# Query and key parts laid out as dimension, head, query in DRAM, and six stack slots filled by three transfers

## The chip, the cores and the metric

One core of one Trainium2 chip. The metric is the device time of one execution in microseconds (us), the median over several runs. The core has TensorE (PE; its weight loads are PEld), VectorE (DVE), ScalarE (ACT), GpSimd (POOL), and SyncE (SP), whose only work here is to issue DMAs. DMAs issued from SP, ACT and POOL run on 16 DMA engines.

## The reference, cut to what matters

Two transformer layers on x of [8 batches, 256 tokens, 256]. Each layer is a cross attention (queries from the normalised x, keys and values from a context of the same shape) and a mixture of experts. There are 16 heads of 16 dimensions. Layer 0 is dense and masked:

```
qh = proj(q, Wq, bq); kh = proj(k, Wk, bk); vh = proj(v, Wv, bv)
score = einsum('bhnd,bhmd->bhnm', qh, kh)
score = where(mask, -1e9, score); attn = softmax(score)
x = einsum('bhnm,bhmd->bhnd', attn, vh)
```

Layer 1 does the same by blocks of 64 keys, with a softmax within each block and a sum over repeated blocks ("sparse" in the code). Layer 0's mixture has 4 experts with gelu, layer 1's has 8 experts with relu, the best 2 of them mixed.

## The kernel before, in words

The program runs five phases: setup, dense attention, mixture 0, sparse attention, mixture 1. Both attentions are the function `attention`; `sparse` tells them apart.

An attention goes through 8 batches in rounds. In round i TensorE makes the transposed scores (`scores_k`, line 1050) and the outputs of batch i, the plain scores of batch i+1 (`scores_q`, line 1027) for the row maxima that VectorE takes (line 801), and the projections of batch i+2. The order is written by hand, head by head: `number` (line 304) says how many heads of the next batch's plain scores stand at each of the 16 steps of a round.

Scores are made in bf16 with float32 accuracy by splitting. A projected query or key, qf or kf, is split by ScalarE, VectorE and (sparse only) GpSimd into three bf16 parts: high, middle and low (`high`, `middle`, `rest`, `low`). They stand in `parts[n]` of [128, 3, 2, 256], n = 0 for the query, 1 for the key; a partition is one of 128 (head, dimension) pairs of a tile, two tiles make the 16 heads. One matmul over 96 rows sums the six products that matter, so each of `qs[p]` and `ks[p]` of [128, 16, 256] has six slots of 16 rows, one row for a dimension, with all heads and tokens along it. Slot s holds part Q_PART[s] of the query and K_PART[s] of the key (lines 36 and 37). Going from (head, dimension) on partitions to dimension on partitions is done through DRAM, by SP's queue alone:

- `store_parts(b)` (line 358) waits until both halves of the stack of batch b-1 have landed (lines 361 and 362), then for each of query and key until its parts are ready, and stores it with one transfer of 384 KB into `parts_dram` of [2, 3, 256, 256], rows of 512 bytes (line 365). ScalarE's `high` of the next batch waits until the store has landed (line 574).
- `stack(b, p, half)` (line 367) waits for the store and fills eight heads of the query's six slots and then of the key's six, one transfer of 64 KB for a slot (line 376). `scores_q` waits for the lower half ahead of head 0 and for the upper half ahead of head 8 (lines 1030 and 1032).
- `max_rows(b, p)` (line 379) copies the maxima, split in two, into rows 96 and up of the query's stack; `scores_k` waits for them.

SP's order in a round i (line 449): load the context of batch i+2, upper half of the stack of batch i+1, stores and lower half of batch i+2, maxima of batch i+1. At the start of an attention it is (line 423 on): key store of batch 0, the key's stack with all heads at once, query store, both halves of the query's stack (`store_part`, `stack_first`), rows of constants, stores and lower half of batch 1. In the dense attention a 1 KB store of the keys that no query sees (line 442) comes behind that; ScalarE waits for it (line 684) before it goes on with the mask's copies (line 652), which TensorE needs. In the sparse attention 1 MB of the mixture's results is fetched (line 434) between the first stack and batch 1's stores.

## Time and profile before

| | |
|---|---|
| median of 3 runs | 1026.71 us (1021.74 to 1027.05) |
| the profiled execution | 1022.73 us |
| its span, first to last instruction | 1021.0 us |
| mean granted TensorE clock | 0.896 of full speed |
| PE, DVE, ACT, POOL busy | 81%, 63%, 45%, 42% of the span |
| dense attention | from about 15 to 300 us |
| sparse attention | from about 515 to 770 us |
| DMA packets | 127715, 95.10 MB, of them 15994 under 512 B |

Times in the trace count from the first instruction. A timeline row has start, duration, engine, line, operation and its tiles, and in brackets the idle time before it and what ended that. SPq and ACTq are the queues from which DMAs are issued: their duration is that of the issue, not of the transfer. A row with x6 or x12 stands for so many instructions of one kind in a row, and its duration is that of all of them. In the view of the DMA queues a stretch is cut into 40 slices, each digit the busy share of the 16 engines in tenths; a queue has its packets, its MB and its share, which is the time that its packets took as a share of 16 engines over the stretch.

### The profile page before, as it was taken

Reading aid. Unit: us, or ns where it says so; the run is one execution under the profiler, and the core shown is the slowest. Engines: PE = TensorE matmul, PEld = TensorE weight load, DVE = VectorE, ACT = ScalarE, POOL = GpSimd, SP = SyncE. Lnnn points to the kernel's source line nnn. Section 1 sums busy time; section 2 is a strip of 40 time slices with the busy share of each in tenths; the row PEclk is TensorE's granted clock in tenths of the full one; section 3 lists DMA queues with packets and bytes.
Section 4 is the critical chain, followed back from the end, with each engine's and each line's share of the span. In section 5 each row is a group of like instructions: output and inputs, shape, how many; then the busy total and the mean of one; then the engine's idle time right before and its main releaser. Section 6 shows DMA issues by size and latency. Waiting matters only on the chain. (4 is left out here: it accounts for less than half of the span.)

```text
span 1021.0 us, 19967 instructions
## 1 busy us (share of the span) xinstructions
PE 831.7 (81%) x6406; PEld 628.1 (62%) x6407; DVE 645.3 (63%) x1350; ACT 457.2 (45%) x763; POOL 424.6 (42%) x412
## 2 busy tenths in 40 slices
PE   5448999999984869999955899999885639999954
PEld 4326656566542859999832566666553639999941
DVE  5456688887733632222258799999976756656657
ACT  4254434444341344444241666666562225555522
POOL 2104676656783022222121355556453015555522
PEclk9678999999997579999975999999997559999987
DMA  6604445445412201111066555554311202222235
GB/s 170 136 23 124 106 105 143 110 126 116 120 43 69 97 27 42 32 41 32 22 119 170 134 137 131 139 142 137 100 45 53 83 22 68 70 70 72 70 113 169
DMA packets 127715, 95.10 MB, mean 93 GB/s; under 512 B 15994, under 2 KB 120607, under 8 KB 127520
## 3 DMA queue, kind: packets, MB, share of 16 engines
q1 hardware_dynamic: 104976, 58.75, 23.3%
q10 hardware_dynamic: 17104, 20.25, 6.0%
q0 software_dynamic: 5568, 15.25, 5.0%
q8 instruction: 37, 0.61, 0.3%
q14 instruction: 30, 0.25, 0.1%
HBM read 66.88 MB, written 26.50 MB: 91 GB/s over the span
## 5 line engine op out<-in xcount | busy, mean ns | idle before, releaser
L719 ACT ACTIVATE a_pt<-ps 128x512 f32<-128x512 f32 x256 | 144.9, 598 | 162.5 <-PE ps L1059 146.0
L477 POOL TENSOR_TENSOR a_pt<-a_pt,a_counts 128x512 int32<-128x512 int32 x128 | 163.8, 1303 | 120.7 <-ACT a_pt L719 120.0
L801 DVE TENSOR_REDUCE a_m<-ps 128x2 f32<-128x512 f32 (+1 forms) x256 | 164.6, 680 | 53.7 <-PE ps L1039 35.7
L1036 PE MATMUL ps<-a_ks,a_qs 96*128 96x256 bf16 x512 | 115.1, 294 | 46.2 <-DVE a_m L801 21.8
L1839 PE MATMUL ps<-f_xsT,f_w 128*128 128x128 f32 x1232 | 150.8, 279 | 0.0
L1839 PEld LDWEIGHTS ps<-f_xsT,f_w 128*128 128x128 f32 x1232 | 146.2, 196 | 0.1
L1869 PE MATMUL ps<-w,f_hT 128*128 x616 | 142.8, 380 | 2.1 <-DVE f_y L1676 1.3
L1869 PEld LDWEIGHTS ps<-w,f_hT 128*128 128x128 f32 x616 | 112.6, 190 | 15.8 <-issue 2.9
L1649 DVE TENSOR_TENSOR f_hT<-ps,f_b 128x512 f32<-128x512 f32 (+1 forms) x58 | 50.2, 866 | 111.0 <-PE ps L1839 109.9
L830 DVE RECIPROCAL a_sums<-a_sums 128x128 f32<-128x128 f32 x128 | 112.8, 919 | 6.4 <-ACT a_out L606 6.4
L1059 PE MATMUL ps<-a_qs,a_ks 99*128 99x256 bf16 (+1 forms) x512 | 94.9, 277 | 18.3 <-ACT a_pt L719 11.0
L1036 PEld LDWEIGHTS ps<-a_ks,a_qs 96*128 96x128 bf16 x512 | 47.1, 101 | 94.5 <-DVE a_m L801 49.6
L1423 POOL DMA_INDIRECT f_xs<-normed,f_source x58 | 59.3, 1023 | 106.9 <-DVE f_source L1642 83.9
L1487 ACT COPY f_w<-w 128x1024 f32 (+1 forms) x58 | 76.6, 1325 | 26.7 <-issue 16.6
L1498 ACT ACTIVATE f_hT<-f_hT 128x512 f32<-128x512 f32 (+1 forms) x58 | 44.7, 770 | 88.8 <-DVE f_hT L1649 88.8
L1059 PEld LDWEIGHTS ps<-a_qs,a_ks 99*128 99x128 bf16 (+1 forms) x512 | 44.5, 99 | 52.6 <-ACT a_pt L719 22.8
L1086 PE MATMUL ps<-a_pt,a_vz 128*32 128x256 f32 x1024 | 70.9, 396 | 5.3 <-POOL a_pt L477 4.0
L1086 PE MATMUL ps<-a_pt,den_ones 128*32 128x256 f32 x1024 | 69.5, 390 | 0.0
L1039 PE MATMUL ps<-floor,identb 128*128 128x256 bf16 (+1 forms) x256 | 67.2, 291 | 0.0
L1438 POOL DMA_INDIRECT results<-f_y,f_target x39 | 40.1, 1027 | 57.4 <-DVE f_y L1676 57.4
L1438 POOL DMA_INDIRECT results<-y_carried,f_target x19 | 18.7, 986 | 104.3 <-DVE y_carried L1678 104.3
L485 POOL TENSOR_TENSOR a_sums<-a_sums,a_times 128x256 f32<-128x256 f32 x32 | 23.2, 726 | 91.9 <-DVE a_sums L830 91.7
(286 smaller groups left out, 1264.4 us busy)
## 6 DMA issues: line engine op xcount, KB each, us to landing
w<-in_L_ffn_W ACTq DMA_DIRECT2D x32, 512.0 KB, 4.1
parts<-a_parts SPq DMA_DIRECT2D x32, 384.0 KB, 3.0
a_qs<-parts SPq DMA_DIRECT2D x192, 64.0 KB, 2.8
a_ks<-parts SPq DMA_DIRECT2D x168, 64.0 KB, 2.9
normed<-f_xn SPq DMA_DIRECT2D x8, 512.0 KB, 3.3
w<-results SPq DMA_DIRECT2D x10, 256.0 KB, 6.5
ctx<-in_ctx SPq DMA_DIRECT2D x8, 256.0 KB, 3.3
ctx_carried<-in_ctx SPq DMA_DIRECT2D x8, 256.0 KB, 4.2
```

Source lines behind the costliest of these rows:

```text
L477: nc.gpsimd.tensor_tensor(bits, bits, counts[p][:, :], ALU.mult).then_inc(s["p"], 1)
L719: nc.scalar.activation(pt[:, n % PB, :], ps_st[:, n % 2, :], ACT.Exp).then_inc(s["p" if sparse else "exp"], 1)
L801: nc.vector.tensor_reduce(dst, src, AX.X, ALU.max).then_inc(s["max"], 1)
L830: nc.vector.reciprocal(quarter, quarter).then_inc(s["rec"], 1)
L1036: op = nc.tensor.matmul(ps_s[:, n % 2, t * S:(t + 1) * S], qs[p][0:SROWS, head(n), t * P:(t + 1) * P], ks[p][0:SROWS, head(n), :], start=T ...
L1039: op = nc.tensor.matmul(ps_s[:, n % 2, t * S:(t + 1) * S], c.identb[:, :], c.floor[:, bass.ds(QT * b + t, 1), :].rearrange("p o k -> p (o ...
L1059: op = nc.tensor.matmul(ps_st[:, n % 2, t * S:(t + 1) * S], ks[p][0:KROWS, head(n), t * P:(t + 1) * P], qs[p][0:KROWS, head(n), :], start= ...
L1086: op = nc.tensor.matmul(out, lhs, rhs, start=start, stop=stop, tile_position=(0, 32 * g), skip_group_check=not sparse)
L1423: nc.gpsimd.indirect_dma_start(out=xs[q][:, :], out_offset=None, in_=xn_dram[:, :], in_offset=bass.IndirectOffsetOnAxis(ap=source[:, j:j + ...
L1487: nc.scalar.copy(w1[p][:, :], c.w1[:, bass.ds(e * (KT * F), KT * F)]).then_inc(s["w1"], 1)
L1839: op = nc.tensor.matmul(ps_h[p][:, f * P:(f + 1) * P], w1[p][:, k * F + f * P:k * F + (f + 1) * P], xsT[p][:, k, :], start=k == 0, stop=k ...
L1869: op = nc.tensor.matmul(ps_y, hT[p][:, f, :], c.w2[:, bass.ds(e * (FT * D) + f * D, D)], start=f == 0, stop=f == FT - 1)
```

## The change

The parts stand in DRAM as [2, 3, dimension, head, token]. A store is three transfers, one for each part, of 128 KB; its DRAM side is walked head, (dimension, tile), token. The slots are ordered anew: the query's are 0 0 0 1 1 2 and the key's 0 1 2 0 1 0, which pairs the same parts. A half of the stack is three transfers for the query and three for the key: three slots, two slots, one slot. The key's read parts 0 to 2, 0 to 1 and 0, that is 48, 32 and 16 rows; the query's read one part three times, twice and once, by a repeated first dimension. With eight heads a row is 4 KB in a run in DRAM and in the stack, with all heads 8 KB. Waits count 48 for a store where they counted 16, and 48 for each query or key of a half where they counted 96.

```diff
--- before.py
+++ after.py
@@ -33,8 +33,7 @@
 BLOCK = 64
 NBLK = S // BLOCK
 SLOTS = 6
-Q_PART = (0, 0, 1, 0, 2, 1)
-K_PART = (0, 1, 0, 2, 0, 1)
+RUNS = ((0, 0, 3), (3, 1, 2), (5, 2, 1))
 SROWS = SLOTS * DK
 ROUNDS = H // 4
 NEG = float(2 ** 30)
@@ -70,6 +69,25 @@
 
 class Core:
     pass
+
+
+def store_rows(eng, c, n, parts):
+
+
+    for a in range(3):
+        yield eng.dma_start(c.parts_dram[n, a].rearrange("d (t h) q -> h d t q", t=KT), parts[:, a])
+
+
+def stack_rows(eng, c, n, dst, heads):
+
+
+    for first, part, count in RUNS:
+        rows = dst[first * DK:(first + count) * DK, heads, :]
+        if n:
+            yield eng.dma_start(rows, c.parts_dram[1, 0:count, :, heads, :].rearrange("s d h q -> (s d) h q"))
+        else:
+            one = c.parts_dram[0, part, :, heads, :].unsqueeze(0)
+            yield eng.dma_start(rows, one.broadcast_to([count] + list(one.shape)[1:]))
 
 
 def sems(nc, prefix, names):
@@ -298,7 +316,7 @@
         M0, M1 = c.ps[:, 6, :], c.ps[:, 7, :]
         def stacked(b):
 
-            return 2 * SLOTS * 16 * b - SLOTS * 16
+            return 2 * len(RUNS) * 16 * b - len(RUNS) * 16
 
 
         number = (2, 2, 1, 0, 2, 0, 2, 2, 3, 2) if sparse else (4, 2, 0, 2, 3, 0, 2, 0, 2, 1)
@@ -362,19 +380,19 @@
                     sp.wait_ge(s["stack_hi"], left)
                 for n, (split, stored) in enumerate((("q_parts", "q_sent"), ("k_parts", "k_sent"))):
                     sp.wait_ge(s[split], ready)
-                    sp.dma_start(c.parts_dram[n].rearrange("a (t p) q -> p a t q", p=P), parts[n][:, :, :, :]).then_inc(s[stored], 16)
+                    for dma in store_rows(sp, c, n, parts[n]):
+                        dma.then_inc(s[stored], 16)
 
             def stack(b, p, half):
 
-                read, sent = counts(H * (b - 2) + (half + 1) * H // 2, 16 * (b + 1))
+                read, sent = counts(H * (b - 2) + (half + 1) * H // 2, 48 * (b + 1))
                 heads, done = slice(half * H // 2, (half + 1) * H // 2), s["stack_hi" if half else "stack_lo"]
                 if later(b, 2):
                     sp.wait_ge(s["st_ps"], read)
-                for n, (dst, order, stored) in enumerate(((qs[p], Q_PART, "q_sent"), (ks[p], K_PART, "k_sent"))):
+                for n, (dst, stored) in enumerate(((qs[p], "q_sent"), (ks[p], "k_sent"))):
                     sp.wait_ge(s[stored], sent)
-                    for slot, part in enumerate(order):
-                        sp.dma_start(dst[slot * DK:(slot + 1) * DK, heads, :],
-                                     c.parts_dram[n, part].rearrange("(h d) q -> d h q", d=DK)[:, heads, :]).then_inc(done, 16)
+                    for dma in stack_rows(sp, c, n, dst, heads):
+                        dma.then_inc(done, 16)
 
             def max_rows(b, p):
 
@@ -401,15 +419,14 @@
 
             def store_part(b, n):
                 sp.wait_ge(s[("q_parts", "k_parts")[n]], b + 1)
-                sp.dma_start(c.parts_dram[n].rearrange("a (t p) q -> p a t q", p=P), parts[n][:, :, :, :]
-                             ).then_inc(s[("q_sent", "k_sent")[n]], 16)
+                for dma in store_rows(sp, c, n, parts[n]):
+                    dma.then_inc(s[("q_sent", "k_sent")[n]], 16)
 
             def stack_first(n, heads, done):
-                dst, order, stored = ((qs[0], Q_PART, "q_sent"), (ks[0], K_PART, "k_sent"))[n]
-                sp.wait_ge(s[stored], 16)
-                for slot, part in enumerate(order):
-                    sp.dma_start(dst[slot * DK:(slot + 1) * DK, heads, :],
-                                 c.parts_dram[n, part].rearrange("(h d) q -> d h q", d=DK)[:, heads, :]).then_inc(s[done], 16)
+                dst, stored = ((qs[0], "q_sent"), (ks[0], "k_sent"))[n]
+                sp.wait_ge(s[stored], 48)
+                for dma in stack_rows(sp, c, n, dst, heads):
+                    dma.then_inc(s[done], 16)
 
             def mark_rows():
                 sp.wait_ge(s["mark"], 3 if sparse else 2)
@@ -434,7 +451,7 @@
                 fetch(3)
             else:
                 mark_rows()
-            sp.wait_ge(s["k_first"], SLOTS * 16)
+            sp.wait_ge(s["k_first"], len(RUNS) * 16)
             store_parts(1)
             stack(1, 1, 0)
             if not sparse:
@@ -571,7 +588,7 @@
             def high(b, n, src, ready, sent, done):
                 act.wait_ge(ready, b + 1)
                 if later(b):
-                    act.wait_ge(sent, 16 * b)
+                    act.wait_ge(sent, 48 * b)
                 nc.scalar.copy(parts[n][:, 0], src[:, :, :]).then_inc(done, 1)
 
             def middle(b, n, src, rested, done):
@@ -1162,7 +1179,7 @@
                 turn_x_first(1)
                 queries(1)
                 pe.wait_ge(s["kf"], 2)
-                pe.wait_ge(s["k_first"], SLOTS * 16)
+                pe.wait_ge(s["k_first"], len(RUNS) * 16)
             else:
                 turn_c_first(0)
                 turn_x_first(0)
@@ -1180,7 +1197,7 @@
                 sum_floor(3, 0)
                 pe.wait_ge(s["v"], 2)
                 keys(1, 1)
-                pe.wait_ge(s["k_first"], SLOTS * 16)
+                pe.wait_ge(s["k_first"], len(RUNS) * 16)
             for n in range(H):
                 scores_q(0, 0, n)
                 if not sparse and n in (4, 5, 6):
@@ -1917,7 +1934,7 @@
 def program(nc, ins, out):
     c = Core()
     c.out = out
-    c.parts_dram = nc.dram_tensor("parts", [2, 3, D, S], BF16, kind="Internal").ap()
+    c.parts_dram = nc.dram_tensor("parts", [2, 3, DK, H, S], BF16, kind="Internal").ap()
     c.unseen_dram = nc.dram_tensor("unseen_keys", [B, S], BF16, kind="Internal").ap()
     with ExitStack() as st:
         def sb(name, shape, dt=F32):
```

## Rows read from the trace of the kernel before

**Rows 1.** The page's DMA issues (tiles, engine, count, KB each, us to landing).
```profile
parts<-a_parts SPq DMA_DIRECT2D x32, 384.0 KB, 3.0
a_qs<-parts SPq DMA_DIRECT2D x192, 64.0 KB, 2.8
```

**Rows 2.** Waits on the stacked query tile: what ended idle time (us, times).
```profile
  DMA a_ks<-parts: 1.4, 3
```

**Rows 3.** Timeline, dense start: SP, TensorE, ScalarE (start, us, engine, line, operation).
```profile
24.57 0.38 SPq L404 DMA_DIRECT2D parts<-a_parts  x1
27.34 2.79 SPq L411 DMA_DIRECT2D a_ks<-parts  x6
30.18 0.45 SPq L404 DMA_DIRECT2D parts<-a_parts  x1
36.55 5.51 SPq L411 DMA_DIRECT2D a_qs<-parts  x12
...
41.65 0.37 PE L1036 MATMUL ps<-a_ks,a_qs 96*128 96x256 bf16 x1 [9.15 <-DMA a_qs<-parts]
...
45.43 0.97 SPq L365 DMA_DIRECT2D parts<-a_parts  x2
...
53.86 0.29 SPq L442 DMA_DIRECT2D unseen_keys<-w  x1
...
55.99 1.25 ACTq L661 DMA_DIRECT2D a_ks<-unseen_keys  x2
...
57.98 0.61 PE L1152 MATMUL ps<-w,ones 128*128 128x512 bf16 x1 [6.57 <-ACT kept L652]
```

**Rows 4.** Timeline, from one dense round to the next: SP, TensorE, VectorE.
```profile
162.95 0.38 SPq L365 DMA_DIRECT2D parts<-a_parts  x1
...
166.68 2.80 SPq L376 DMA_DIRECT2D a_ks<-parts  x6
...
172.26 0.28 PE L1036 MATMUL ps<-a_ks,a_qs 96*128 96x256 bf16 x1
...
173.50 2.68 DVE L801 TENSOR_REDUCE a_m<-ps 128x2 f32<-128x512 f32 x4
```

**Rows 5.** All transfers that read or write the parts in DRAM.
```profile
DMA to landing us min/median/max: 2.2/2.9/6.4
```

**Rows 6.** Timeline, one sparse round: SP, TensorE, VectorE.
```profile
598.96 1.52 SPq L365 DMA_DIRECT2D parts<-a_parts  x2
...
611.84 0.61 PE L1036 MATMUL ps<-a_ks,a_qs 96*128 96x256 bf16 x4
...
613.16 1.28 DVE L801 TENSOR_REDUCE a_m<-ps 128x8 f32<-128x512 f32 x2
```

**Rows 7.** DMA queues, 24 to 27.5 us: the first store.
```profile
DMA packets 784, 0.39 MB, mean 112 GB/s; under 512 B 16, under 2 KB 784, under 8 KB 784
...
q1 hardware_dynamic: 784, 0.39, 42.1%
```

**Rows 8.** DMA queues, 155.4 to 156.4 us: weights in 4 KB rows.
```profile
q10 hardware_dynamic: 88, 0.36, 90.2%
```

**Rows 9.** DMA queues, 743 to 747 us: two row copies of [4, 16, 256].
```profile
DMA  0000000000012222002223110000000000000000
...
DMA packets 136, 0.07 MB, mean 16 GB/s; under 512 B 8, under 2 KB 136, under 8 KB 136
```

**Rows 10.** Timeline, start of the sparse attention: SP and TensorE.
```profile
534.08 5.53 SPq L411 DMA_DIRECT2D a_qs<-parts  x12
...
541.98 0.96 SPq L365 DMA_DIRECT2D parts<-a_parts  x2
...
553.83 1.01 PE L1036 MATMUL ps<-a_ks,a_qs 96*128 96x256 bf16 x4 [1.21 <-issue]
...
559.01 1.11 PE L984 MATMUL ps<-ident,a_xn 128*128 128x128 f32 x4 [0.76 <-DVE a_xn L761]
```

**Rows 11.** Timeline, TensorE's first matmul after a gap in a dense round.
```profile
99.83 0.39 PE L1036 MATMUL ps<-a_ks,a_qs 96*128 96x256 bf16 x1 [2.27 <-DVE a_m L801]
```


## The prediction, made before the changed kernel was run

> **What bounds the kernel now.** I read the profile in this order: the list of DMA issues, who waits for the stacked tiles, the timelines of SP with TensorE, VectorE and ScalarE at the start of each attention and over one round of each, and last the DMA queues in short stretches, for the price of a piece. The list of issues shows how many transfers the change touches: 32 stores of 384 KB, and the query's half of the stack as 192 transfers of 64 KB that land after 2.8 us [rows 1]. In the middle of the attentions TensorE is the busiest engine and hardly waits for a stack: 1.4 us in three waits for the key's [rows 2]. So a faster stack has little to give there, but a later one has no room either, and the rows show how little.
>
> At the start of the dense attention SP's queue is the path [rows 3]. The first key store (24.57) lands at 27.34, the query store is issued at 30.18 behind the key's six stack transfers and lands only at 36.55, and TensorE starts the scores at 41.65 after a wait of 9.15 us. SP then goes on to batch 1: stores at 45.43, twelve stack transfers, and behind them a 1 KB store of the unseen keys at 53.86. ScalarE stands until that has landed (55.99), and TensorE waits 6.57 us for ScalarE's next copy (57.98). The scores' own start has that much cover; the 1 KB store has none.
>
> In a dense round the key store is issued at 162.95, the key's six stack transfers start at 166.68, the last of them about 2.3 us later, and TensorE begins the next batch's scores at 172.26 [rows 4]. With a landing of 2.9 us [rows 5] that last transfer is there at 171.9. This is a tie; VectorE, which comes to its first maximum at 173.50, lends about 0.7 us more (four matmuls, 0.55 us, lie between). In a sparse round the stores go at 598.96, the scores start at 611.84, VectorE's first maximum is at 613.16 [rows 6]: some 0.9 us of room.
>
> **The change part by part.** *Fewer issues.* Twelve stack transfers a half become six, a store becomes three. At 0.46 us an issue (5.51 us for twelve, [rows 3]) SP saves 3.6 us a batch. I cost this at nothing: SP stands waiting for parts in every round, and where it is the path it will wait for landings, below.
>
> *Larger pieces.* Heads and queries become one run of 4 KB for a half (8 KB for all heads) where a piece was 512 bytes. A 512-byte piece holds an engine for 0.421 x 16 x 3.5 us / 784 = 0.030 us [rows 7], a 4 KB piece for 0.902 x 16 x 1.0 us / 88 = 0.164 us [rows 8]. Per byte that is a third less.
>
> *How many engines carry a transfer.* This decides. Besides its data each transfer sends some packets under 512 bytes. The store, whose sides begin with 128 partitions, is 768 pieces of 512 bytes and 16 small ones [rows 7]. The two row copies at the end of the sparse attention write [4, 16, 256] from 64 partitions: 128 pieces and 8 small ones, four for each, and the DMA engines are 0.2 to 0.3 busy, which is four of sixteen [rows 9]. So the first dimension sets the share of engines, four for a count of 4. Of the new transfers, the key's begin with 48, 32 and 16 rows on both sides: all 16 engines. The query's read a part that is repeated, so their source begins with 3, with 2, and (the single one) with 16: I take 3, 2 and 16 engines. The new store's DRAM side begins with 8 (heads of one tile): 8 engines. The Trainium skill says the same in "DMA: Bandwidth & Descriptors", section "Rules for kernel authors": a leading zero-stride broadcast of c copies confines the whole DMA to at most c engines. By it the sum is the one below, without it rival A's; the trace agrees for a count of 4, and shows no such broadcast.
>
> *Prices that follow.* A half of the query: each of three engines has 16 rows of 4 KB (2.6 us), then each of two another 16, then one row: 33 x 0.164 = 5.4 us on the busiest engine, if both sets begin with the same engine. Spread evenly it would be 6 x 0.164 = 1.0 us, as the key's half is. If the sets do not share an engine it is 2.7 us. I take 5.4, because the four-engine copies show a fixed small share and nothing that moves sets about. A store has 96 pieces on eight engines, 2.9 us for 1.45. What a transfer takes besides moving: for the store 2.77 - 1.45 = 1.3 us; for a 64 KB read, 8 pieces or 0.24 us, 2.2 to 2.9 us in all [rows 5], so 2.0 to 2.7, of which I take 2.3. In a chain that begins with a store I put the store's 1.3 ahead and the other 1.0 behind the last read. An engine takes transfers of one queue in turn: the query store issued behind the key's stack took 6.4 us [rows 3, 5].
>
> *Dense start.* Key store lands at 28.8 (+1.45). The key's stack is 12 x 0.164 = 2.0 us per engine; the query store lands behind it at 28.8 + 1.3 + 2.0 + 2.9 = 35.0, 1.5 earlier than now. The first query half lands at 35.0 + 5.4 + 2.3 = 42.7: 1.0 late, which the 6.57 us wait covers. The second half lands at 35.0 + 10.8 + 2.3 = 48.1, and SP waits for it before batch 1's stores (lines 361 and 362), 2.7 later than 45.43. Behind it: 1.3 + 5.8 (two stores) + 5.4 + 1.0 and then the 1 KB store, at 61.6 or a little later for 55.99, **+5.7**. If that store is not held up on a narrow engine, the key's store lands at 48.1 + 7.1 = 55.2, SP issues three more (1.4 us), and the 1 KB store lands 2.1 later as now, at 58.7, +2.7. I take +5, nearer the full queue, since it was seen to hold a store back.
>
> *Dense rounds,* six whose scores wait for a stack made in the round before: 162.95 + 1.3 + 2.9 + 5.4 + 1.0 + 1.0 = 174.55 for the last key half; with 0.55 for matmuls VectorE's first maximum moves from 173.50 to 175.1. **+1.6** a round, +1.2 to +1.9 by the ends of the latency; I take 1.5, **+9** in all.
>
> *Sparse start* [rows 10]. The query store still lands near 534.1. The second half lands at 534.1 + 13.1 = 547.2 where SP now stores at 541.98. Then on the busy engine: 64 KB of the 1 MB fetch that is issued behind it (about 3 us, estimated from 16 pieces of 4 KB at 2.6 and 128 of 512 bytes at 3.9), two stores, query, key: 546.2 + 3 + 5.8 + 5.4 + 1.0 + 1.0 = 562.4. Four score matmuls take 1.0 us there, the first transposed ones about half of that, so the token transposes, now at 559.01, come at 563.9, +4.9; with the shorter latency and the fetch not in the way +1.5. I take **+4**.
>
> *Sparse rounds,* six: 598.96 + 1.3 + 5.8 + 5.4 + 1.0 + 1.0 = 613.5 for scores at 611.84; the first maximum moves from 613.16 to 613.9, +0.7 (0.4 to 1.1), **+4** in all.
>
> Upper halves are issued as a round begins and used some ten microseconds later; they cost nothing, and the cover is gone only if the round's weight loads come beside them.
>
> **Sum:** 5 + 9 + 4 + 4 = 22 us (ends 2.7 + 7 + 1.5 + 2.5 = 14 and 5.7 + 11.4 + 4.9 + 6.6 = 29). The profiled execution took 1022.73 us, with a span of 1021.0; 1022.7 + 22 = **1045**. That execution is 4 us under the median of the three runs, 1026.71; their spread, 1021.74 to 1027.05, is about 0.5%, and 0.5% (5 us) is about what a measurement of this kernel can tell from no change.
>
> **The rivals.** *A: all sixteen engines carry the query.* Then the second half at the dense start lands near 39.3, batch 1's stores wait only for their parts (about 40.7, as the parts follow the query store that lands 1.5 earlier), and the 1 KB store, whose way from there is 1.3 + 5.8 + 1.4 + 2.1, lands near 51.3: -4.7. The sparse start's row copies come 1 to 2 us sooner; the rounds tie as now. About 1016. For it: the queue of SP is the path at 30 to 54 [rows 3]. Against it: the four-engine copies [rows 9]. The Trainium skill's same page and section also advises to coalesce many small transfers into one large one; by that alone this would be the outcome. It decides at the dense start, from the point where a half of the query takes under 3 us. Chance 0.12, of which 0.09 over 0.5% faster.
>
> *B: narrow, but the three and the two do not share an engine,* 2.7 us a half. The dense round's last key lands at 171.9 as now; the dense start's second half at 42.7, the 1 KB store near 53.3 (-2.7); the sparse start about even. 1020. Against it only that I know no row that moves a set. Chance 0.12: 0.09 within 0.5%, 0.03 faster.
>
> *C: longer gaps lower TensorE's clock.* After a gap of 2.27 us the same matmul takes 0.39 us where 0.28 is usual [rows 11, 4], the lower of the two clock levels. If gaps of that size come at each dense boundary, some 6 us of TensorE work at 0.39 for 0.28 costs 2 us or a little more in each round: 1045 + 15 = 1060, six dense rounds and some sparse ones. Chance 0.10.
>
> *D: it doesn't do what it says:* heads and queries are not joined and pieces stay at 512 bytes, 7.9 us a half on the narrow engines; 2.5 more in each of 12 rounds: 1075. Chance 0.04.
>
> **How the numbers follow.** Forecast 0.62 (1038 to 1052), A 0.12, B 0.12, C 0.10, D 0.04. Slower by over 0.5%: 0.61 + 0.10 + 0.04 = 0.75; within 0.5%: 0.09 + 0.03 + 0.01 = 0.13; faster: 0.09 + 0.03 = 0.12. The range takes in the forecast with its ends, B, and C as far as 1063; A and D are left out: 1019 to 1063.
>
> **What would show it.** Right: the query's 192 KB and 128 KB transfers land after 5 to 8 us, the key's after a normal time if not queued behind them; a stretch with only those has few small packets and a DMA share of 0.1 to 0.3; TensorE waits for stacked tiles at each dense round's start; ScalarE's unseen-key copies start near 61. Wrong: landings under 3.5 us for the query's large transfers, or TensorE's dense rounds no further apart than now. If the starts move and the rounds don't, the tie had room that I didn't see.

## The result, and the profile after

The changed kernel takes 1111.99 us (median of four runs, 1109.85 to 1116.95), the kernel before 1026.53 us; the ratio is 1.0851, with a 95% interval of 1.0801 to 1.0900. That is 85 us more, where 1045 us was forecast (18 more) and the range ended at 1063. The profiled execution took 1116.95 us with a span of 1115.2; against the span of before, 1021.0, it is 94.2 us longer, because that one lies at the low end of its runs and this one at the high end of its own.

The page's list of DMA issues (tiles, engine, count, KB each, median us to landing; no time where landings could not be told apart) shows the new transfers, which answer to [rows 1]:

```profile
parts<-a_parts SPq DMA_DIRECT2D x96, 128.0 KB
a_qs<-parts SPq DMA_DIRECT2D x32, 192.0 KB
a_ks<-parts SPq DMA_DIRECT2D x30, 128.0 KB, 5.7
```

The waits of the whole kernel (who waited, for what: us, times, longest), for [rows 2]:

```profile
PE ps L1053 <- DMA a_ks<-parts: 61.9, 13, 6.4
PE ps L1053 <- DMA a_qs<-parts: 25.7, 2, 14.1
```

TensorE hardly waited for a stack before; now 13 of its waits end with the key's part of it, 4.8 us each. The key's own transfers use all 16 engines; on those that the query's use too, they stand behind them.

The timeline of the dense start (start us, us, engine, line, operation), for [rows 3]:

```profile
30.53 1.85 SPq L78 DMA_DIRECT2D parts<-a_parts  x3
37.45 3.79 SPq L90 DMA_DIRECT2D a_qs<-parts  x6
...
46.43 0.37 PE L1053 MATMUL ps<-a_ks,a_qs 96*128 96x256 bf16 x1 [14.10 <-DMA a_qs<-parts]
51.72 3.94 SPq L78 DMA_DIRECT2D parts<-a_parts  x6
...
60.00 0.28 SPq L459 DMA_DIRECT2D unseen_keys<-w  x1
67.49 1.25 ACTq L678 DMA_DIRECT2D a_ks<-unseen_keys  x2
69.48 0.61 PE L1169 MATMUL ps<-w,ones 128*128 128x512 bf16 x1 [16.64 <-ACT kept L669]
...
79.68 1.21 SPq L405 DMA_DIRECT2D a_qs<-a_mp  x2
```

The two halves of the query, issued at 37.45, are there at 51.72, where SP goes on: 14.3 us for 13.1 forecast. The 1 KB store of the unseen keys, issued at 60.00, has landed at 67.49, 7.5 us later; before it took 2.1 [rows 3]. TensorE's wait behind it is 16.64 us for 6.57. The last row is the first copy of row maxima (`max_rows`), by which the start is measured further below.

One dense round, for [rows 4]:

```profile
185.57 1.80 SPq L78 DMA_DIRECT2D parts<-a_parts  x3
187.56 1.94 SPq L90 DMA_DIRECT2D a_qs<-parts  x3
190.16 1.24 SPq L87 DMA_DIRECT2D a_ks<-parts  x3
...
201.13 0.39 PE L1053 MATMUL ps<-a_ks,a_qs 96*128 96x256 bf16 x1 [6.40 <-DMA a_ks<-parts]
```

From the key's store to the scores it is 15.6 us, where 11.6 was forecast and 9.3 measured before. This round is the longest; on the mean, without the first round of each kernel, it is 15.1 us for 9.4. The first matmul takes 0.39 us for 0.28, the lower of TensorE's two clock levels, as after the gap in [rows 11]. Cut into these two stretches, store to scores and scores to the next store, a dense round reads so, after and then before (a table of windows: from:to, length; busy us and count of TensorE, its weight loads, VectorE, ScalarE, GpSimd; granted clock, DMA share, GB/s):

```profile
185.60:201.10 15.50, 8.23 (x90) 4.09 (x90) 9.41 (x16) 3.85 (x7) 9.94 (x8) 0.92 0.55 125
201.10:224.00 22.90, 22.34 (x179) 15.80 (x179) 16.12 (x22) 9.75 (x18) 10.69 (x9) 0.91 0.24 79
```

```profile
162.90:172.20 9.30, 8.31 (x91) 4.18 (x90) 8.12 (x16) 3.85 (x7) 7.53 (x7) 1.00 0.68 134
172.20:194.00 21.80, 20.35 (x178) 14.80 (x178) 17.07 (x23) 9.84 (x18) 13.13 (x10) 1.00 0.39 114
```

Of the 7.3 us that this round lost, 6.2 stand in the first stretch, in which the engines do about the work that they did before. In the second the granted clock is 0.91 for 1.00, TensorE is busy for 2.0 us more with about as many matmuls, and the end moves by 1.1.

A sparse round, again after and then before:

```profile
633.40:650.80 17.40, 9.47 (x120) 4.59 (x112) 11.77 (x18) 8.74 (x16) 6.45 (x7) 0.95 0.57 133
650.80:666.40 15.60, 15.57 (x118) 11.80 (x122) 12.68 (x18) 9.63 (x18) 6.12 (x7) 0.84 0.27 93
```

```profile
599.00:611.80 12.80, 12.03 (x132) 7.52 (x124) 12.25 (x20) 7.83 (x15) 6.51 (x7) 1.00 0.53 143
611.80:626.50 14.70, 13.83 (x122) 9.91 (x122) 13.88 (x21) 10.53 (x20) 8.84 (x10) 1.00 0.58 132
```

Here the first stretch costs 4.6 us and the one behind it 0.9, with a granted clock of 0.84 for 1.00 and TensorE busy for 15.57 us with fewer matmuls than it did in 13.83. Over four such rounds (633.4 to 765.5 us, before 599.0 to 709.7) the first stretch is 17.2 us for 12.9 and the second 15.9 for 14.8; in the one that starts at 666.4 the split is 3.1 and 2.6, at a clock of 0.80.

Two stretches of the DMA queues tell what a 4 KB piece costs, in the changed kernel. At 202 to 204 us only narrow transfers are moving:

```profile
DMA packets 27, 0.10 MB, mean 51 GB/s; under 512 B 2, under 2 KB 2, under 8 KB 27
q1 hardware_dynamic: 27, 0.10, 12.9%
```

A share of 0.129 of sixteen is two engines: the narrow transfers, seen directly. At 189.9 to 191.0 us, as the lower half of the query begins with its runs of three and of two both issued, it is three engines, and not five:

```profile
q1 hardware_dynamic: 17, 0.07, 20.2%
```

So the two runs share engines. In the stretch of two engines, 25 pieces take 0.129 x 16 x 2.0 / 25 = 0.165 us each, the price of the forecast. At 191.3 to 193.3 us the key's transfers run beside the query's:

```profile
DMA packets 117, 0.36 MB, mean 178 GB/s; under 512 B 30, under 2 KB 30, under 8 KB 117
q1 hardware_dynamic: 117, 0.36, 86.0%
```

Here 87 pieces take 0.86 x 16 x 2.0 / 87 = 0.316 us each, on the mean of all engines at work. The records don't name the engine of a piece; that those on the narrow engines pay it too is argued from the length of their queue, below.

### The profile page after: what moved, and what is told of

It reads as the page before. It is cut to its first block and busy times, and to the rows that moved or that the text cites. A ratio compares the mean times of both kernels' runs of the same rounds, so it can differ in the third digit from the quotient of the medians.

```text
span 1115.2 us, 19844 instructions
## 1 busy us (share of the span) xinstructions
PE 853.6 (77%) x6405; PEld 644.5 (58%) x6407; DVE 648.7 (58%) x1350; ACT 458.0 (41%) x763; POOL 424.6 (38%) x412
## 5 line engine op out<-in xcount | busy, mean ns | idle before, releaser
L1053 PE MATMUL ps<-a_ks,a_qs 96*128 96x256 bf16 x512 | 125.9, 315 | 118.6 <-DMA a_ks<-parts 61.9
L1053 PEld LDWEIGHTS ps<-a_ks,a_qs 96*128 96x128 bf16 x512 | 50.5, 107 | 170.0 <-issue 94.4
L1886 PEld LDWEIGHTS ps<-w,f_hT 128*128 128x128 f32 x616 | 112.6, 190 | 15.8 <-issue 3.0
L1076 PE MATMUL ps<-a_qs,a_ks 99*128 99x256 bf16 (+1 forms) x512 | 98.8, 287 | 13.3 <-ACT a_pt L736 11.0
L1056 PE MATMUL ps<-floor,identb 128*128 128x256 bf16 (+1 forms) x256 | 74.6, 315 | 0.0
L1076 PEld LDWEIGHTS ps<-a_qs,a_ks 99*128 99x128 bf16 (+1 forms) x512 | 46.0, 102 | 48.7 <-ACT a_pt L736 22.7
```

Of the source, the lines that this page charges most:

```text
L1053: op = nc.tensor.matmul(ps_s[:, n % 2, t * S:(t + 1) * S], qs[p][0:SROWS, head(n), t * P:(t + 1) * P], ks[p][0:SROWS, head(n), :], start=T ...
L1056: op = nc.tensor.matmul(ps_s[:, n % 2, t * S:(t + 1) * S], c.identb[:, :], c.floor[:, bass.ds(QT * b + t, 1), :].rearrange("p o k -> p (o ...
L1076: op = nc.tensor.matmul(ps_st[:, n % 2, t * S:(t + 1) * S], ks[p][0:KROWS, head(n), t * P:(t + 1) * P], qs[p][0:KROWS, head(n), :], start= ...
L1886: op = nc.tensor.matmul(ps_y, hT[p][:, f, :], c.w2[:, bass.ds(e * (FT * D) + f * D, D)], start=f == 0, stop=f == FT - 1)
```

## The experiments

Fourteen kernels ran. Each was timed beside the kernel before on the same chip; ratios are to that. The edits are cut to the lines that matter; counts for which somebody waits change with them.

**The query's six slots filled one by one.**

```diff
-            one = c.parts_dram[0, part, :, heads, :].unsqueeze(0)
-            yield eng.dma_start(rows, one.broadcast_to([count] + list(one.shape)[1:]))
+            for slot in range(first, first + count):
+                yield eng.dma_start(dst[slot * DK:(slot + 1) * DK, heads, :], c.parts_dram[0, part, :, heads, :])
```

> The changed kernel, but the query's half of the stack is six transfers of one part each (16 rows on both sides), so nothing is read repeatedly; the stores, the key's stack, the layout in DRAM and the 4 KB pieces stay as changed. Theory N (the repeated parts confine the query's transfers to three and two engines, and that is most of the 85 us): a dense round falls from 37.6 us to 31 to 33 us, the query's transfers land in 2.5 to 4.5 us, TensorE's waits for the key's stack fall from 62 us to under 15 us, the time is 1020 to 1050 us. Theory S (the stores, three transfers on eight engines with issues of 0.57 us, are most of it): the time stays over 1085 us and a dense round over 35 us. Theory P (4 KB pieces slow each other down when all engines read, 0.3 to 0.5 us a piece for 0.164, and that is most of it): over 1075 us, and key transfers still land after 4 us or more.

Measured: 1028.41 us, ratio 1.0042 (1.0020 to 1.0063); dense rounds 31.2 us. Stores and the key's stack are those of the change, and nearly the whole loss is gone. N holds; S and P fall as the main cause. From the key's store to the scores it is 9.2 us again on the mean (15.1 in the change).

**The same transfers with the 16 dimensions first.**

```diff
-            yield eng.dma_start(rows, c.parts_dram[1, 0:count, :, heads, :].rearrange("s d h q -> (s d) h q"))
+            yield eng.dma_start(rows, c.parts_dram[1, 0:count, :, heads, :].rearrange("s d h q -> d s h q"))
...
-            one = c.parts_dram[0, part, :, heads, :].unsqueeze(0)
-            yield eng.dma_start(rows, one.broadcast_to([count] + list(one.shape)[1:]))
+            one = c.parts_dram[0, part, :, heads, :].unsqueeze(1)
+            yield eng.dma_start(rows, one.broadcast_to([DK, count] + list(one.shape)[2:]))
```

> The changed kernel with the same transfers, bytes and pieces; only the order of the stacked rows is turned from part, dimension to dimension, part, so that a repeated part stands behind the 16 dimensions and a transfer begins with 16 instead of with 3 or 2. Theory N: the query's transfers use all 16 engines, a half of the query moves in about 1.5 us, a dense round is 30 to 33 us, the time is 1015 to 1045 us. Theory S: over 1085 us, since the stores are as before. Theory P: over 1075 us, since the pieces are as before. If the number of engines does not follow the first dimension, the query's transfers are as narrow as now and nothing moves: 1105 to 1117 us.

Measured: 1026.13 us, ratio 1.000 (0.9981 to 1.0019). Bytes, pieces, transfers and repeats are as in the change; only what a transfer begins with differs. Its round and, at 166.0 to 166.9 us, its DMA queue:

```profile
161.85 1.80 SPq L78 DMA_DIRECT2D parts<-a_parts  x3
163.85 1.84 SPq L90 DMA_DIRECT2D a_qs<-parts  x3
166.65 1.80 SPq L87 DMA_DIRECT2D a_ks<-parts  x3
...
170.96 0.28 PE L1053 MATMUL ps<-a_ks,a_qs 96*128 96x256 bf16 x1
```

```profile
DMA packets 97, 0.24 MB, mean 265 GB/s; under 512 B 30, under 2 KB 40, under 8 KB 97
q1 hardware_dynamic: 97, 0.24, 86.0%
```

A half of the query now keeps 14 engines busy, and the scores start 9.1 us after the store for 9.3 before. The Trainium skill, "DMA: Bandwidth & Descriptors", section "Rules for kernel authors", says that a leading repeat of c copies holds the whole transfer to c engines at most; two and three engines busy there and fourteen here agree with it.

It is no faster than the kernel before, either. At the dense start its 1 KB store is issued at 53.18 us for 53.86:

```profile
37.51 3.69 SPq L90 DMA_DIRECT2D a_qs<-parts  x6
...
44.15 4.00 SPq L78 DMA_DIRECT2D parts<-a_parts  x6
48.86 1.85 SPq L90 DMA_DIRECT2D a_qs<-parts  x3
...
53.18 0.28 SPq L459 DMA_DIRECT2D unseen_keys<-w  x1
```

Batch 1's stores come 1.3 us sooner than before, from them to the 1 KB store it is 9.0 us for 8.4, both by [rows 3]. So half of what the query's stack won is given back, and the 0.7 us left are too little to be seen in the time.

**A dose: only the run of three repeated.**

```diff
+            if count == 3:
+                yield eng.dma_start(rows, one.broadcast_to([count] + list(one.shape)[1:]))
+            else:
+                for slot in range(first, first + count):
+                    yield eng.dma_start(dst[slot * DK:(slot + 1) * DK, heads, :], c.parts_dram[0, part, :, heads, :])
```

> A dose of the suspected cost: the changed kernel, with only the query's run of three read repeatedly (16 rows of 4 KB on each of three engines); its other three slots are transfers of one part on 16 engines. So the busiest engine has about 16 + 3 pieces of a query half where the change has 33. Theory N: the time lies between, 1055 to 1090 us, a dense round 33.5 to 36 us; if the shared engines of the three and the two did not matter (only the widest repeat does), it is above 1095 us. Theories S and P: over 1085 and over 1075 us, no different from the run with six single transfers.

Measured: 1076.08 us, ratio 1.0477 (1.0407 to 1.0547); dense rounds of 33.2 to 36.5 us, 35.0 on the mean. One of the longest, in the two stretches:

```profile
171.30:184.40 13.10, 8.29 (x92) 4.16 (x91) 9.43 (x16) 3.86 (x7) 9.96 (x8) 0.96 0.73 147
184.40:207.80 23.40, 22.91 (x179) 16.38 (x179) 16.14 (x22) 10.06 (x18) 10.70 (x9) 0.88 0.25 77
```

Of the change's 8.51% there remain 4.77%, a share of 0.56; 19 of 33 pieces on the busiest engine are 0.58. From the store to the scores it is 12.6 us on the mean, a share of 0.56 of what the change lost there. If the three and the two did not share engines, the busiest one would have 17 pieces in the change and this run could not be faster. So they share, as the stretch of three engines showed.

**The store alone in three transfers,** in the layout of before.

```diff
-                    sp.dma_start(c.parts_dram[n].rearrange("a (t p) q -> p a t q", p=P), parts[n][:, :, :, :]).then_inc(s[stored], 16)
+                    for a in range(3):
+                        sp.dma_start(c.parts_dram[n, a].rearrange("(t p) q -> p t q", p=P), parts[n][:, a]).then_inc(s[stored], 16)
```

> The kernel before with each store as three transfers, one for each part, in the old layout: 256 pieces of 512 bytes each on 16 engines. It measures what splitting the store costs by itself (some 1 us more of issues on SP for each store, and three completions to wait for). Theory N: two more issues of about 0.4 us each in the chain at the key's store, at most 0.8 us a round over 14 rounds, so 1022 to 1037 us, not over the bound of 0.5 per cent by much. Theory S: a large part of the loss, 1050 us or more, dense rounds over 33 us for 31.3.

Measured: 1026.63 us, ratio 1.0014 (0.9993 to 1.0035): not told apart from the kernel before. Three issues for one are no cause of the loss.

**Why the narrow queue takes 10.7 us in a round: the key's bytes cut.**

```diff
-                    for dma in stack_rows(sp, c, n, dst, heads):
+                    some = slice(heads.start, heads.start + 1) if n and later(b, 2) else heads
+                    for dma in stack_rows(sp, c, n, dst, some):
```

> The changed kernel, in which the key's half of the stack moves one head of the eight of a half from batch 2 on (512-byte pieces for 4 KB; the other heads keep the keys of an earlier batch, so part of the work is left out). It asks why the narrow queue takes 10.7 us in a dense round (189.8 to 200.5) for the 6.4 us that 39 pieces at 0.164 us make. Theory K: the key's pieces on all 16 engines slow the query's on the narrow ones (0.2 to 0.5 us a piece for 0.16); then the scores start some 4 us sooner and a dense round is 32.5 to 34.5 us for 37.6. Theory W: other work slows them (context and weight loads), or they are slow by themselves; then only the key's own six pieces on the narrow engine go, and a dense round is 35.5 to 37 us. Only the dense rounds are read.

Measured: dense rounds of 34.2 to 34.7 us, the first 33.1; the whole 1073.97 us, ratio 1.0487 (1.0455 to 1.0520).

```profile
177.80:189.80 12.00, 8.34 (x92) 4.21 (x91) 9.47 (x17) 3.85 (x7) 10.01 (x8) 1.00 0.38 107
189.80:212.40 22.60, 21.77 (x179) 15.98 (x179) 16.04 (x22) 9.99 (x18) 10.71 (x9) 0.92 0.24 78
```

Of the 15.5 us, 3.5 go with the key's bytes (3.2 on the mean of the rounds). The forecast had 1.0 for these. The rounds are at the upper end of theory K's range, two a little over it, and under W's: the key's pieces slow the query's. The 12.0 us that are left are still 1.4 over the forecast's 11.6 less 1.0; this run does not say what they are. The context's 256 KB, issued at 192.91 in the changed kernel and thus beside the narrow queue, may be a part; that was not tried.

**Another pitch in DRAM:** a ninth, unused head for each eight.

```diff
-    c.parts_dram = nc.dram_tensor("parts", [2, 3, DK, H, S], BF16, kind="Internal").ap()
+    c.parts_dram = nc.dram_tensor("parts", [2, 3, DK, KT, H // KT + 1, S], BF16, kind="Internal").ap()
```

> The changed kernel with another pitch in DRAM: eight heads of a half and one unused head, so that a dimension's rows lie 9 KB apart and a part's 144 KB, where the change has 8 and 128 KB. Pieces stay 4 KB, engines and transfers stay (the key's first stack, all heads, takes six transfers for three). Leaving seven of eight of the key's bytes out took 3.3 us from each dense round, so the key's pieces slow the query's; this asks how. Theory M (the rows' pitch in DRAM): the key's pieces take about 0.16 us for 0.2 to 0.45, a dense round is 34 to 35.5 us for 37.6, the time 1070 to 1092 us. Theory E (sixteen engines that move 4 KB pieces at once share something else): pieces and rounds as in the changed kernel, 36.5 to 38.5 us, 1103 to 1120 us.

Measured: 1107.38 us, ratio 1.0817 (1.0786 to 1.0847); dense rounds 37.3 to 37.9 us. By the packet records (the count is explained below, with the rows) a piece beside 12 or more others takes 0.282 us for 0.311, far from M's 0.16. Theory M falls.

**The key's transfers read one part again.**

```diff
-            yield eng.dma_start(rows, c.parts_dram[1, 0:count, :, heads, :].rearrange("s d h q -> (s d) h q"))
+            one = c.parts_dram[1, part, :, heads, :].unsqueeze(1)
+            yield eng.dma_start(rows, one.broadcast_to([DK, count] + list(one.shape)[2:]))
```

> The changed kernel, in which the key's transfers read one part three times or twice, with the 16 dimensions first, where the change reads three or two parts (the scores then lack products with the key's other parts; same rows, engines, bytes written). The query's transfers are narrow as in the change. If the slowing comes from reading many rows of DRAM at once (theory R), pieces run at about 0.16 to 0.2 us beside the key's, and a dense round is 34 to 35.5 us for 37.6. If it comes from sixteen engines writing 4 KB pieces into the same tiles' partitions (theory W), pieces and rounds stay, 36.5 to 38.5 us. Only the dense rounds are read.

Measured: dense rounds of 37.4 to 37.8 us but for the first, 35.3; the whole 1110.24 us, ratio 1.0868 (1.0810 to 1.0925). How many parts the key's transfers read does not matter; theory R falls, the writing or the engines at work are left.

**The same transfers into other rows.**

```diff
-RUNS = ((0, 0, 3), (3, 1, 2), (5, 2, 1))
+RUNS = ((3, 0, 3), (0, 1, 2), (2, 2, 1))
```

> The changed kernel with its slots in another order: the run of three at rows 48 to 95 (it was at 0 to 47), the run of two at 0 to 31, the single one at 32 to 47. Transfers, engines, pieces and bytes are the same. The Trainium skill, "SBUF - State Buffer", section on the DMA port swizzle, says that partitions 0 to 63 reach eight of sixteen ports and 64 to 127 the other eight. Theory P (the partitions written set the limit): the largest transfers now write both halves, pieces that start beside 12 or more others take 0.25 to 0.28 us for the 0.31 of the changed kernel, and a dense round is 35.8 to 37.0 us for 37.6. Theory G (only the number of engines at work counts): pieces 0.30 to 0.32 us there, and a dense round 37.2 to 38.2 us. A difference under 0.4 us a round tells nothing.

Measured: 1095.80 us, ratio 1.0666 (1.0635 to 1.0697), dense rounds 34.8 to 36.6 us, 35.8 on the mean of five. Over the packet records of the dense rounds (90 to 310 us), a 4 KB piece of SP's queue that begins beside 12 or more others takes 0.227 us (1233 of them) for 0.311 in the changed kernel (1197); beside 5 to 11 others it is no faster, 0.320 for 0.294. A dense round of it, one of the longest, and its DMA queue at 186.0 to 187.5 us:

```profile
179.90:193.10 13.20, 8.24 (x91) 4.12 (x90) 9.44 (x16) 3.85 (x7) 9.97 (x8) 0.96 0.54 144
193.10:216.40 23.30, 22.78 (x179) 16.40 (x179) 16.07 (x22) 10.05 (x18) 10.64 (x9) 0.88 0.24 79
```

```profile
DMA packets 122, 0.36 MB, mean 240 GB/s; under 512 B 34, under 2 KB 34, under 8 KB 122
q1 hardware_dynamic: 122, 0.36, 73.7%
```

88 pieces at 0.737 x 16 x 1.5 / 88 = 0.201 us, for 0.316 where the largest transfers wrote rows 0 to 47; this stretch is a good one of its run, and the mean over the records, 0.227, is the safer figure. Where many engines are at work the rows alone make the pieces faster, a little more than P (here: the partitions) gave them, and the round is at the lower end of P's range; G falls. The rows are not the whole of it, though. In the first two experiments the largest transfers wrote rows 0 to 47 as well, and by the same count a piece took 0.234 us with the query in single slots (1388 of them) and 0.215 with the rows turned (1680). So the 0.31 goes with the narrow transfers beside the others too; how the two act together stays open.

**The 1 KB store ahead of batch 1's stores and stack,** on the changed kernel.

```diff
-            store_parts(1)
-            stack(1, 1, 0)
             if not sparse:
                 sp.wait_ge(s["item"], 4)
                 sp.dma_start(c.unseen_dram[0:2].rearrange("(o b) k -> o (b k)", o=1), c.unseen[:, 0:2 * S]).then_inc(s["unseen_out"], 16)
+            store_parts(1)
+            stack(1, 1, 0)
             max_rows(0, 0)
```

> The changed kernel, with the 1 KB store of the unseen keys issued ahead of batch 1's stores and stack instead of behind them. Theory N+: of the 12 us that the dense attention's start lost, most is this store, held back behind the query's narrow transfers (ScalarE's copies wait for it); the first row copy comes 4 to 12 us sooner and the time is 1098 to 1108 us. Rival: TensorE then waits for batch 1's or batch 0's stack at the same place, and less than 3 us is won: 1108 to 1117 us.

Measured: 1100.94 us, ratio 1.0726 (1.0692 to 1.0760).

```profile
44.19 0.76 SPq L457 DMA_DIRECT2D unseen_keys<-w  x1
...
53.33 1.25 ACTq L678 DMA_DIRECT2D a_ks<-unseen_keys  x2
...
64.87 1.21 SPq L405 DMA_DIRECT2D a_qs<-a_mp  x2
```

The row copies come at 64.87 us for 79.68, more than the 4 to 12 us expected, and 11 us of the median go. Even here the store, issued behind two halves of the query, takes 9 us to land: a 1 KB transfer is held up by the narrow ones ahead of it; behind the key's and the query's stack of before it took 2.1 us [rows 3].

**One store of three parts, kept as dimension, part, head.** Rows turned as in the second experiment.

```diff
-    for a in range(3):
-        yield eng.dma_start(c.parts_dram[n, a].rearrange("d (t h) q -> h d t q", t=KT), parts[:, a])
+    yield eng.dma_start(c.parts_dram[n].rearrange("d a (t h) q -> h d a t q", t=KT), parts[:, :])
```

> The change without its narrow transfers, with one step more: rows stacked as dimension, part (a transfer begins with 16), and the parts kept in DRAM as dimension, part, head, query, so that a store is one transfer again. Against the run with three stores it takes two issues of 0.57 us out of the chain at the key's store. If SP's chain from the key's store to the scores ends on the path, six dense rounds gain up to 1 us each: 1016 to 1021 us. If the rounds are bound by VectorE and TensorE, as the equal times of the kernel before and the turned order say, only the two starts gain: 1020 to 1027 us.

Measured: 1036.57 us, ratio 1.0138 (1.0113 to 1.0162): slower, which neither case had.

```profile
164.11 0.64 SPq L77 DMA_DIRECT2D parts<-a_parts  x1
164.98 3.56 SPq L89 DMA_DIRECT2D a_qs<-parts  x3
170.26 1.52 SPq L86 DMA_DIRECT2D a_ks<-parts  x3
```

Parts in DRAM now stand dimension, part, head, query. From the key's store to the key's stack it is 6.2 us, where three transfers took 4.8 (161.85 to 166.65) and the one of before 3.7 [rows 4]. Fewer issues did not make the store land sooner. Why one transfer of 768 pieces on eight engines lands later than three of 256 was not tried and stays open.

**The early 1 KB store on three kernels without narrow transfers:** the one with one store, the one with turned rows, and the kernel before. The edit is the one shown above for the changed kernel.

> The kernel with one store and turned rows, with the 1 KB store of the unseen keys issued ahead of batch 1's stores and stack. If ScalarE's wait for this store (12.5 us, with TensorE waiting 6.6 us behind it) is on the path of the dense start, 3 to 7 us are won: 1013 to 1021 us. If TensorE then waits for batch 1's parts or for VectorE at the same place, the time is that of the kernel with one store, within 2 us: 1020 to 1027 us.

Measured: 1028.27 us, ratio 1.006 (1.0027 to 1.0092), 8 us under the same kernel with the late store. It is over both ranges; these were set before that kernel's own time was known, 10 us over the 1026 of the turned rows.

> The change with its rows turned to dimension, part (16 engines for every stack transfer), three stores, and the 1 KB store of the unseen keys ahead of batch 1's stores and stack. That store's place took 11 us off the changed kernel and 8 us off the one with one store; here, without a narrow queue, its wait of 12.5 us on ScalarE covers 6.6 us of TensorE: 1016 to 1022 us, against 1026 with the old place. If VectorE is behind it, 1022 to 1028 us.

Measured: 1020.60 us, ratio 0.9960 (0.9941 to 0.9979).

> The kernel before, with nothing of the change, and the 1 KB store of the unseen keys ahead of batch 1's stores and stack. It tells what of the gain of the run beside it belongs to the change: if the change itself (turned rows) brings nothing, both come to the same time within 3 us, 1016 to 1023 us; if fewer, larger pieces help at the start once this store is out of the way, this one is 3 to 6 us later than the other.

Measured: 1017.11 us, ratio 0.9923 (0.9895 to 0.9951). It is not later than the run with turned rows but 3.5 us sooner, though the intervals overlap. Its first row copy:

```profile
60.02 1.18 SPq L387 DMA_DIRECT2D a_qs<-a_mp  x2
```

**Turned rows, early store and the 9 KB pitch,** three edits shown above together.

> The run with turned rows and the early 1 KB store, with the pitch of 9 KB and 144 KB in DRAM. If the pitch slows the key's pieces (theory M), they take about 0.16 us here for about 0.24 there, the key's stack lands some 1 us sooner; the rounds are bound by VectorE and TensorE, so only the starts gain: 1013 to 1021 us. By theory E nothing moves: within 2 us of the run without the pitch.

Measured: 1016.06 us, ratio 0.9925 (0.9899 to 0.9950). This one and the kernel before with the early store are the fastest kernels here, 8 to 9 us (0.8%) under the kernel before, and equal. So the gain is the store's place, which needs nothing of the change; the layout and the large pieces, cured of the narrow transfers, bring nothing that can be measured. This run is 4.5 us under the one without the pitch (1020.60), in M's range and outside the 2 us of theory E, but the intervals overlap and its pieces are no faster: beside 12 or more others 0.231 us for 0.225. So M's mechanism is not seen, and whether the pitch gains something in another way is not settled.

## Why the prediction was wrong in size

*How many engines carry a transfer.* Held. The query's repeated parts run on three and two engines, the three and the two share them, and this is the cause of the loss: with the same bytes on 16 engines it is gone.

*What a piece costs on a narrow engine.* This is the step that failed: the 33 x 0.164 = 5.4 us for a half of the query. The forecast took 0.164 us from a stretch of weight loads [rows 8] and used it for every piece in a round. Alone a piece does take 0.165. But in a round the key's transfers start while the query's queue is moving, and then a piece takes 0.316 us on the mean of the engines at work. Store to scores became 15.6 us for 11.6: less the forecast's 4.2 for the store and 1.0 behind the last read, the busiest engine's 33 + 6 pieces took 10.4 us for the 6.4 reckoned, 0.27 us each (9.9 us on the mean of the rounds). That the narrow engines pay the price follows from this length and from the next figures: cutting the key's bytes won 3.5 us, other rows 2.3. The weight loads of [rows 8] had fourteen of sixteen engines at work too, but a load of 512 KB in rows of 4 KB goes into 128 partitions, the key's largest transfer into 48, and no narrow transfer ran beside it; the price was right for that stretch and no constant.

*The terms.* Dense start: +5 forecast, +11.9 measured, by the row copies at 79.68 and, before, at 67.76:

```profile
67.76 1.17 SPq L387 DMA_DIRECT2D a_qs<-a_mp  x2
```

Of this, the query store's landing gave 2.4 (37.45 for 35.0 forecast), the two halves 1.2 (14.3 for 13.1), and the way from batch 1's stores to the landed 1 KB store 2.3 (15.8 us for 13.5). With the +5.7 reckoned in full that is 11.6; taking 5 left out another 0.7. The hold on the 1 KB store was foreseen. With the early store in both kernels the row copies come at 64.87 and 60.02, 4.9 us apart, so its place carries 7 of the 11.9. Little of this is seen in the whole time: the two ratios, 1.0726 and 0.9923, lie 8.0% apart, where the change alone cost 8.5%.

Dense rounds: +9 forecast for six, some 39.7 measured (the query's stack of the sparse start is issued 51.6 us later, less 11.9). The tie that was read in [rows 4] was real: every us of the chain went into the round. Against the 1.5 a round, some 3.5 us are the price of a piece (15.1 for 11.6), 0.7 the room that VectorE was to lend and that does not show, and 0.9 the stretch behind the scores, which is 22.7 us for 21.8 on the mean.

Sparse start: +4 forecast, 9.6 measured, by these rows for [rows 10]:

```profile
585.72 3.75 SPq L90 DMA_DIRECT2D a_qs<-parts  x6
...
601.09 3.74 SPq L78 DMA_DIRECT2D parts<-a_parts  x6
...
620.20 1.06 PE L1001 MATMUL ps<-ident,a_xn 128*128 128x128 f32 x4
```

The two halves took 15.4 us for 13.1, and the transposes come 61.2 us later than in [rows 10].

Sparse rounds: +4 forecast, 33.0 measured (94.2 less 61.2, all that lies behind the transposes). On the mean of four rounds the way to the scores grew by 4.3 us for 0.7: it takes 17.2 us where the forecast's terms make 14.5, and the 0.9 us of room were not lent. The stretch behind grew by about 1 us, at a granted clock of 0.80 to 0.89 for 1.00. Rival C, given a chance of 0.10, fits that: TensorE's work takes longer behind the waits, and some 1 us a round, in the dense rounds as in the sparse, goes with it. No run took the clock away and left the waits, so this share is argued.

*Fewer issues and larger pieces* were costed at nothing and at a third less a byte. The kernel with turned rows, at 1026.13 us, shows that both together, with the store in three transfers, are worth nothing here.

*The rivals.* A: the transfers were narrow, and with sixteen engines the time is 1026, not 1016. B falls by the dose and by the three engines at 189.9 to 191.0 us. D falls: pieces are 4 KB in the records. C fits a small part of the result, about 1 us a round.

## What to carry to other kernels

A transfer that begins with a repeat of two or three runs on two or three engines; turn the order so that the dimension of 16 begins it, and here the same bytes cost nothing. Price a piece by a stretch in which as many engines write the same partitions, with the same transfers beside them, not by one that looks alike in size; in a tie that repeats each round an error of 4 us in such a price counts once a round. And look for a small transfer that somebody waits for behind large ones in a queue: moving one 1 KB store was worth more here than all that the layout could have given.

## What the runs showed of the hardware that was not expected

A 4 KB piece takes 0.165 us beside one other engine and 0.316 us while the key's transfers run, whose largest writes rows 0 to 47; sixteen such are 16 x 4096 / 0.316 = 207 GB/s. Over the records, beside 12 or more other pieces, it is 0.311 us in the changed kernel and 0.227 with the largest transfers, the key's and the query's, at rows 48 to 95 (289 GB/s by the same sum). How many parts were read (0.295), and at which pitch (0.282), made less difference. Without narrow transfers it is 0.215 to 0.234 us with the largest at rows 0 to 47.

The Trainium skill, "SBUF — State Buffer", section "Door 1: The DMA port swizzle (why `[64,N]` ≈ `[32,N]`)", says that partitions 0 to 63 reach only eight of the sixteen ports, some 218 GB/s, and 64 to 127 the other eight. The 207 GB/s and the gain by other rows agree with it. That it is these ports is argued from this agreement, not shown by itself, and the faster pieces at the same rows without narrow transfers say that the rows alone don't settle the price.
